# A Mamba layer with an expert layer on one core: the sum that gives dt moves from GpSimd to TensorE and ScalarE, with another order of work in a unit

## The chip, the cores and the metric

The program runs on one core of a Trainium2 chip. The metric is the time of one execution on the device in microseconds. Five engines take part, with the names that the profile uses: PE (TensorE: matmuls, PEld its weight loads), DVE (VectorE), ACT (ScalarE), POOL (GpSimd) and SP, which here only issues DMAs. Each runs its own list of instructions in order, and waits on semaphores for the others.

## The reference

Two sequences of 2048 tokens are looked up in a table of 64 columns a token (a slice of its 512). Then comes one layer, two Mamba blocks (one forward, one backward in time) behind a shared projection and convolution, and after it a layer in which each token goes through one of 32 experts:

```
h = table[ids][:, 192:256]
n0 = layernorm(h) ; proj = (layernorm(n0) * g + b) @ in_w.T ; x0, gate = split(proj) ; act = silu(conv(x0))
for each direction:                       # backward: act flipped in time
    x, z = split(act @ in_w.T) ; x = silu(conv(x))
    dt = softplus(x_dbl[:, :R] @ dt_w.T + dt_b) ; B, C = the rest of x_dbl = x @ xproj_w.T
    state = state * exp(dt * A) + dt * x * B          # 128 channels x 16 states, step by step in time
    y = sum(state * C) + x * D ; y = (y * silu(z)) @ out_w.T
h = h + n0 + (concat(forward, backward) * silu(gate)) @ out_w.T
h = h + relu(relu(n @ W1[e] + b1[e]) @ W2[e] + b2[e])   # n = layernorm(h), e = the best expert of the token
```

All of it is in float32.

## The kernel before

The work is cut into 16 units (`UNITS`): a stretch of 512 tokens (`T`) of one sequence in one direction. Units 0 to 3 are the first sequence forward, 4 to 7 the same backward, 8 to 15 the second sequence. A unit has 128 channels times 16 states. Its state tensor `st` has four quarters (`r`, four states each) of four pieces (`q`, 32 channels by four states on the 128 partitions, 512 tokens), so 16 scans a unit. There is no scheduler: each engine's list is written out by hand, as functions called in loops over the units.

For each quarter of a unit: the input, duS times a row of B, is made by POOL for quarters 0 and 2 (`input_product`, B copied to all partitions by DMA as `repB`) and by DVE for 1 and 3 (B as a PE product in the PSUM bank SHORT, `b_rows`). ACT writes exp(dt * A) for each piece into one of three PSUM banks (`decay`), DVE scans it over time (`scan`, L1483). ACT keeps the last column as `carry` (`keep_last`). POOL multiplies the quarter by C (`by_c`, L493), PE sums its states into the PSUM bank Y (`sum_states`, "the fold", 16 small products a unit). With all four folds done, DVE multiplies Y by z (`y_by_z`, L1489, "y times z"), PE projects (`way_out`), DVE multiplies by the gate (`by_gate`), PE projects again (`partial`), DVE adds to the residual.

Each unit also prepares a later one: PE makes the input of the softplus for unit u + 2 (`pre`, bank PRE), its rows of B and C (`bc`), the convolution of unit u + 3 (`conv`, bank PRE again), z (`zed`, bank ZED). ACT computes the softplus as max(v, 0) + log(1 + exp(-|v|)) in pieces `v_`, `e_`, `l_`; DVE takes the rounding error of 1 + e (`log1p_error`), and dt = v + (l - error). dt and du = dt * x go to DRAM and come back spread over the partitions as `dtS` and `duS`, with B and C likewise.

ACT's silus need another table than exp and log, so they are gathered once a unit into `burst`, with a table load on either side. `between(u, p)` says on ACT and on DVE what is done behind the p-th of the unit's 16 decays or scans; on PE the calls stand in a row in the loop over u. Expert work of eight 512-token blocks is spread over units (`ENDS`, `QUICK`), the last block after the last unit. `add_nought` multiplies by a tile of zeros and adds to Y; it changes nothing in Y, and stands ahead of the folds.

## Time and profile before

| | us |
|---|---|
| median of 3 runs | 614.59 |
| the runs | 611.37, 614.59, 614.71 |
| the profiled execution | 615.69 |
| its span (first to last instruction) | 613.6 |
| mean granted clock of PE | 0.911 of 2.4 GHz |

The profile page gives each engine's busy time as a share of the span. A busy engine is not always the one that others wait for, so the page is read with the views that tell who waited for whom, and by stretches of time. Units can be told apart by the product y times z, which runs once in each.

### The profile page before, as it was taken

What the parts mean: (1) busy time and instruction counts of PE and PEld (TensorE: products, weight loads), DVE (VectorE), ACT (ScalarE), POOL (GpSimd) and SP (SyncE); (2) the same over time, 40 slices, a digit from 0 to 9 for tenths busy, and PEclk for the clock granted to TensorE, in tenths of its full rate; (3) what the DMA queues carried; (4) which work ended last, traced back from release to release, by engine and by line L of the source; (5) the groups of instructions that cost most, each with busy time, mean ns of one, the idle gap of its engine ahead of it and who ended that gap; (6) DMA issues with size and microseconds to landing.
All of it is one profiled execution on the core that took longest, in us unless ns stands there. A gap on an engine that the chain in (4) does not pass through costs nothing.

```text
span 613.6 us, 5803 instructions
## 1 busy us (share of the span) xinstructions
PE 501.8 (82%) x1691; PEld 185.3 (30%) x1691; DVE 492.6 (80%) x606; ACT 359.4 (59%) x636; POOL 510.6 (83%) x186
## 2 busy tenths in 40 slices
PE   2586975778987988888998888888887887888897
PEld 1232321323323232323333332333232323333243
DVE  3445977668979597979899989988998899799941
ACT  1357656366575656656777576747674765354532
POOL 5602878998989799898999999999999999988600
PEclk9788877688899797879999899989999999789999
DMA  6609595976454726574551975297419751900000
GB/s 59 20 5 222 116 211 92 194 181 151 113 132 115 156 76 137 125 154 108 132 137 53 210 183 125 67 192 187 112 59 209 175 121 52 201 14 10 8 2 17
DMA packets 51010, 71.06 MB, mean 116 GB/s; under 512 B 16499, under 2 KB 17443, under 8 KB 50979
## 3 DMA queue, kind: packets, MB, share of 16 engines
q1 hardware_dynamic: 47986, 69.36, 48.9%
q0 software_dynamic: 1024, 1.05, 3.7%
q10 hardware_dynamic: 1968, 0.29, 0.3%
q8 instruction: 13, 0.21, 0.2%
q14 instruction: 19, 0.15, 0.1%
HBM read 60.19 MB, written 10.49 MB: 115 GB/s over the span
## 4 chain that ended last, share of the span: by engine, by line
DVE 25%; PE 23%; POOL 23%; issue 17%; ACT 7%; SPq 2%; DMA 1%; another core or an unknown queue 1%; POOLq 0%; DVEq 0%; ACTq 0%
DVE st L1483 15%; POOL st L493 11%; POOL st L484 8%; PE ps L693 4%; DVE st L1468 4%; PE ps L705 3%; ACT ps L1067 2%; PE ps L793 2%; PE ps L611 2%; PE ps L809 2%; PE ps L726 1%; PE ps L680 1%; POOL l_ L470 1%; POOL dt L473 1%
## 5 line engine op out<-in xcount | busy, mean ns | idle before, releaser
L493 POOL TENSOR_TENSOR st<-st,repC 128x2048 f32<-128x2048 f32 x63 | 284.9, 4529 | 12.4 <-ACT carry L1073 10.8
L1483 DVE TENSOR_TENSOR_SCAN st<-ps,carry,st 128x512 f32<-128x512 f32 x192 | 234.9, 1267 | 20.9 <-ACT ps L1067 9.8
L1067 ACT ACTIVATE ps<-dtS,negA 128x512 f32<-128x512 f32 x256 | 169.6, 680 | 54.0 <-DVE st L1483 50.2
L484 POOL TENSOR_TENSOR st<-duS,repB 128x2048 f32<-128x2048 f32 x30 | 135.8, 4528 | 8.6 <-PE ps L705 8.6
L693 PE MATMUL ps<-Bw,nought 128*128 128x512 f32 x194 | 108.7, 674 | 0.0
L705 PE MATMUL ps<-st,fold 128*32 128x512 f32 x504 | 73.2, 655 | 26.2 <-POOL st L493 26.1
L1483 DVE TENSOR_TENSOR_SCAN st<-ps,zero,st 128x512 f32<-128x512 f32 x64 | 78.7, 1269 | 11.0 <-ACT ps L1067 7.4
L1468 DVE TENSOR_TENSOR st<-duS,ps 128x2048 f32<-128x2048 f32 x33 | 74.9, 2268 | 9.7 <-PE ps L680 6.2
L458 POOL DMA_INDIRECT x<-in_L_tok_ple_table,idx x32 | 30.7, 961 | 40.4 <-DMA dtS<-dt_dram 28.3
L624 PE MATMUL ps<-act,wT 128*128 128x512 f32 x128 | 58.1, 596 | 0.0
L1073 ACT ACTIVATE carry<-st 128x4 f32<-128x4 f32 x48 | 9.7, 203 | 75.7 <-DVE st L1483 75.7
L693 PEld LDWEIGHTS ps<-Bw,nought 128*128 128x128 f32 x194 | 36.8, 210 | 53.5 <-issue 53.5
L680 PE MATMUL ps<-xr,Bw 128*128 128x512 f32 x68 | 38.5, 649 | 4.2 <-DVE st L1468 3.7
L705 PEld LDWEIGHTS ps<-st,fold 128*32 128x32 f32 x504 | 10.3, 112 | 80.7 <-POOL st L493 50.3
L793 PE MATMUL ps<-xfT,w 64*128 64x512 f32 x64 | 33.9, 609 | 0.0
L624 PEld LDWEIGHTS ps<-act,wT 128*128 128x128 f32 x128 | 23.9, 192 | 29.3 <-issue 28.3
L1100 ACT ACTIVATE tall<-ps,b 128x512 f32<-128x512 f32 x32 | 21.8, 681 | 16.6 <-PE ps L793 16.4
L646 PE MATMUL ps<-xr,dtproj 128*128 128x512 f32 x32 | 20.7, 733 | 11.7 <-DVE e_ L1397 6.5
L717 PE MATMUL ps<-zr,wT 128*128 128x512 f32 x32 | 21.1, 745 | 10.0 <-DVE zr L1489 10.0
L638 PE MATMUL ps<-act,wT 128*128 128x512 f32 x32 | 19.9, 708 | 11.2 <-DVE x L1393 6.7
L970 ACT ACT_TABLE_LOAD x17 | 21.8, 1283 | 9.8 <-issue 9.5
L726 PE MATMUL ps<-wT,ga 128*128 128x64 f32 x128 | 20.4, 311 | 8.5 <-DVE ga L1495 8.5
(134 smaller groups left out, 610.0 us busy)
## 6 DMA issues: line engine op xcount, KB each, us to landing
repC<-bc_dram SPq DMA_DIRECT2D x64, 256.0 KB, 7.6
duS<-du_dram SPq DMA_DIRECT2D x60, 256.0 KB, 4.4
dtS<-dt_dram SPq DMA_DIRECT2D x60, 256.0 KB, 7.6
repB<-bc_dram SPq DMA_DIRECT2D x60, 128.0 KB
dt_dram<-dt SPq DMA_DIRECT2D x16, 256.0 KB, 2.2
du_dram<-du SPq DMA_DIRECT2D x16, 256.0 KB, 2.2
bc_dram<-bc_sb SPq DMA_DIRECT2D x16, 64.0 KB
dtS<-dt_dram SPq DMA_DIRECT2D x8, 128.0 KB, 3.2
```

Of the source, the lines that this page charges most:

```text
L458: pool.indirect_dma_start(out=x0[:, t, :], out_offset=None, in_=rows, in_offset=bass.IndirectOffsetOnAxis(ap=idx[:, t:t + 1], axis=0),).th ...
L484: pool.tensor_tensor(st[:, r], duS[:, u % 2], row, ALU.mult).then_inc(sem("dbu_pool"), 1)
L493: pool.tensor_tensor(st[:, r], st[:, r], row, ALU.mult).then_inc(sem("hc_ready"), 1)
L624: mm = pe.matmul(ps[:, bank, :], conv_wT(way(u), k), act_at(u, 6 - k if way(u) else k), start=(k == 0), stop=(k == 3))
L680: pe.matmul(ps[:, SHORT, :], Bw[:, way(u), r, :], x_of(u), start=True, stop=True) \
L693: pe.matmul(ps[:, Y, :], nought[:], flat(Bw[:, 0]), start=start, stop=False, skip_group_check=True)
L705: mm = pe.matmul(ps[32 * q:32 * q + 32, Y, :], fold[:], st[:, r, q], start=False, stop=(r == NR - 1), skip_group_check=True)
L726: mm = pe.matmul(ps[:, SHORT, t * DM:t * DM + DM], ga[:, t * P:t * P + P], wT[:, 14, DM * way(u):DM * way(u) + DM], start=True, stop=True)
L793: pe.matmul(ps[:, bank, :], w1[:, 8 * k:8 * k + 8, :].rearrange("p e h -> p (e h)"), xfT[0:DM, :], start=False, stop=True).then_inc(sem("h ...
L1067: sc.activation(decay_bank(u, r, q), dtS[:, u % 2, q], ACT.Exp, scale=negA[:, way(u), q, r:r + 1]).then_inc(sem("decay_ready"), 1)
L1468: dve.tensor_tensor(st[:, r], duS[:, u % 2], row, ALU.mult).then_inc(sem("dbu_dve"), 1)
L1483: dve.tensor_tensor_scan(st[:, r, q, order], decay_bank(u, r, q)[:, order], st[:, r, q, order], first, ALU.mult, ALU.add).then_inc(sem("sc ...
```

## The change

POOL's two sums for dt (l - error, then v + l) go. PE adds the three tiles in the bank PRE, as products with the identity, with minus the identity (`minus`, a new tile) and with the identity again (`sum_dt`); ACT copies the bank to `dt` (`dt_out`). POOL keeps du = dt * x (`dt_times_x`), now behind its third product with C. The gathers of the second sequence's 16 tiles, before in groups of 8, 4 and 4, are now in groups of 6 (ahead of POOL's constants), 6 and 4. The zeros ahead of the folds go, except those at the start and the end of the program. The order of calls changes in PE's loop and in both `between`, of which a few lines stand here.

```diff
-            def softplus(u):
-
-                pool.wait_ge(sem("sp_l"), u + 1)
-                pool.wait_ge(sem("sp_c"), u + 1)
-                pool.tensor_tensor(l_[:], l_[:], e_[:], ALU.subtract).then_inc(sem("sp_log1p"), 1)
-                pool.wait_ge(sem("sp_log1p"), u + 1)
-                wait(pool, "dt_in_dram", 16 * u)
-                pool.tensor_tensor(dt[:], v_[:], l_[:], ALU.add).then_inc(sem("dt_ready"), 1)
+            def dt_times_x(u):
                 pool.wait_ge(sem("dt_ready"), u + 1)
                 wait(pool, "du_in_dram", 16 * u)
                 pool.wait_ge(sem("x_ready"), u + 1)
...
+            for t in range(TB, TB + 6):
+                gather(t)
             ch.step(pool.memset(fold[:], 0.0))
...
                 by_c(u, 0)
...
-                if 2 < u + 2 < UNITS:
-                    softplus(u + 2)
                 by_c(u, 1)
                 if u + 1 < UNITS:
                     input_product(u + 1, 0)
                 by_c(u, 2)
-                if u == 0:
-                    for t in range(TB + 12, TILES):
-                        gather(t)
-                    softplus(2)
+                if u + 2 < UNITS:
+                    dt_times_x(u + 2)
...
+            def sum_dt(u):
+
+                pe.wait_ge(sem("sp_c"), u + 1)
+                pe.matmul(ps[:, PRE, :], ident[:], l_[:], start=True, stop=False)
+                pe.matmul(ps[:, PRE, :], minus[:], e_[:], start=False, stop=False)
+                pe.matmul(ps[:, PRE, :], ident[:], v_[:], start=False, stop=True).then_inc(sem("dt_ps"), 1)
...
+                if u + 2 < UNITS:
+                    sum_dt(u + 2)
                 if is_unit(u - 1):
-                    add_nought(2)
-                    sum_states(u - 1, 2)
+                    sum_states(u - 1, 3)
...
+            def dt_out(u):
+                sc.wait_ge(sem("dt_ps"), u)
+                wait(sc, "dt_in_dram", 16 * u)
+                sc.activation(dt[:], ps[:, PRE, :], ACT.Copy).then_inc(sem("dt_ready"), 1)
...
                 if p == 8:
+                    if u + 2 < UNITS:
+                        dt_out(u + 2)
...
                 if p == 14:
...
+                    burst(u)
...
+                    if u + 2 < UNITS:
+                        log1p_error(u + 2)
```

`pre` and `conv` of a later unit, which write the bank PRE, now wait for `dt_ready` (ACT's copy) instead of `sp_l` and `sp_c`. DVE's `log1p_error` moves from p = 6 to p = 0, `y_by_z` from p = 3 to p = 4.

Three places show the new order. In these rows stands the line, the operation, out<-in, the shape and the semaphores waited for. POOL from unit 5's product with the first quarter of C to the same of unit 6, before:

```order
L493 TENSOR_TENSOR st<-st,repC 128x2048 [waits carried,scanned,repC_in_1]
L470 TENSOR_TENSOR l_<-l_,e_ 128x512 [waits sp_c,sp_l]
L473 TENSOR_TENSOR dt<-v_,l_ 128x512 [waits dt_in_dram,sp_log1p]
L477 TENSOR_TENSOR du<-dt,xr 128x512 [waits x_ready,du_in_dram,dt_ready]
L493 TENSOR_TENSOR st<-st,repC 128x2048 [waits carried,scanned]
L484 TENSOR_TENSOR st<-duS,repB 128x2048 [waits folded,repB_in_0,duS_in_0]
L493 TENSOR_TENSOR st<-st,repC 128x2048 [waits carried,scanned] x2
L484 TENSOR_TENSOR st<-duS,repB 128x2048 [waits folded,repB_in_0,duS_in_0]
L493 TENSOR_TENSOR st<-st,repC 128x2048 [waits carried,scanned,repC_in_0]
```

The same piece of POOL's list now:

```order
L487 TENSOR_TENSOR st<-st,repC 128x2048 [waits carried,scanned,repC_in_1]
L487 TENSOR_TENSOR st<-st,repC 128x2048 [waits carried,scanned]
L478 TENSOR_TENSOR st<-duS,repB 128x2048 [waits folded,repB_in_0,duS_in_0]
L487 TENSOR_TENSOR st<-st,repC 128x2048 [waits carried,scanned]
L471 TENSOR_TENSOR du<-dt,xr 128x512 [waits x_ready,du_in_dram,dt_ready]
L487 TENSOR_TENSOR st<-st,repC 128x2048 [waits carried,scanned]
L478 TENSOR_TENSOR st<-duS,repB 128x2048 [waits folded,repB_in_0,duS_in_0]
L487 TENSOR_TENSOR st<-st,repC 128x2048 [waits carried,scanned,repC_in_0]
```

The two sums are gone, and du (L477, now L471) stands behind the third product with C instead of the first.

PE from the start of unit 8 (`pre` of unit 10) to the way out of unit 7, before:

```order
L646 MATMUL ps<-xr,dtproj 128x512 [waits sp_c,dtproj_ready,sp_l,x_ready]
L680 MATMUL ps<-xr,Bw 128x512 [waits dbu_dve]
L693 MATMUL ps<-Bw,nought 128x512 x2
L705 MATMUL ps<-st,fold 32x512 [waits hc_ready]
L705 MATMUL ps<-st,fold 32x512 x3
L657 MATMUL ps<-xr,wT 32x512 [waits dbu_dve,x_ready]
L693 MATMUL ps<-Bw,nought 128x512
L705 MATMUL ps<-st,fold 32x512 [waits hc_ready]
L705 MATMUL ps<-st,fold 32x512 x3
L733 MATMUL ps<-ident,xf 128x128 [waits xf_ready]
L733 MATMUL ps<-ident,xf 128x128
L717 MATMUL ps<-zr,wT 128x512 [waits bc_in_sbuf,yz_ready]
```

PE from the same product on, now:

```order
L636 MATMUL ps<-xr,dtproj 128x512 [waits dtproj_ready,dt_ready,x_ready]
L677 MATMUL ps<-xr,Bw 128x512 [waits dbu_dve]
L702 MATMUL ps<-st,fold 32x512 [waits hc_ready]
L702 MATMUL ps<-st,fold 32x512 x3
L654 MATMUL ps<-xr,wT 32x512 [waits dbu_dve,x_ready]
L642 MATMUL ps<-l_,ident 128x512 [waits sp_c]
L643 MATMUL ps<-e_,minus 128x512
L644 MATMUL ps<-v_,ident 128x512
L702 MATMUL ps<-st,fold 32x512 [waits hc_ready]
L702 MATMUL ps<-st,fold 32x512 x3
```

The fold of quarter 2 no longer has zeros ahead of it, and the three sums (L642 to L644) stand between the projection to the rows of B and C (L654) and the fold of quarter 3.

ACT from the last decays of unit 11 into unit 12, before:

```order
L1067 ACTIVATE ps<-dtS,negA 128x512 [waits scanned] x3
L1028 ACT_TABLE_LOAD [waits conv_ps,dbu_dve]
L1028 ACTIVATE xr<-ps,conv_b 128x512 [waits folded]
L1035 ACTIVATE zr<-ps 128x512 [waits z_ps,way_out]
L970 ACT_TABLE_LOAD
L1067 ACTIVATE ps<-dtS,negA 128x512 [waits scanned,dtS_in_0]
L994 ACTIVATE sq<-xc 128x256 [waits centred]
L1041 ACTIVATE v_<-ps,dt_b 128x512 [waits dt_ready,pre_ps]
L1042 ACTIVATE e_<-ps,dt_b 128x512
L1046 ACTIVATE e_<-e_ 128x512 [waits sp_a]
L1067 ACTIVATE ps<-dtS,negA 128x512 [waits scanned] x3
```

ACT's list now, from the table load ahead of unit 11's silus:

```order
L1024 ACT_TABLE_LOAD [waits conv_ps,dbu_dve]
L1024 ACTIVATE xr<-ps,conv_b 128x512 [waits folded]
L1031 ACTIVATE zr<-ps 128x512 [waits z_ps,way_out]
L966 ACT_TABLE_LOAD
L1068 ACTIVATE ps<-dtS,negA 128x512 [waits scanned]
L1106 ACTIVATE moeT<-ps 128x256 [waits moe_ps]
L1068 ACTIVATE ps<-dtS,negA 128x512 [waits scanned,dtS_in_0]
L990 ACTIVATE sq<-xc 128x256 [waits centred]
L1037 ACTIVATE v_<-ps,dt_b 128x512 [waits dt_ready,pre_ps]
L1038 ACTIVATE e_<-ps,dt_b 128x512
L1042 ACTIVATE e_<-e_ 128x512 [waits sp_a]
L1046 ACTIVATE ps<-e_ 128x512 [waits sp_e]
```

The burst (table load, two silus, table load) stands ahead of the sixteenth decay instead of behind it, and the softplus goes on behind exp without decays in between.

## Rows read from the trace of the kernel before

**Rows 1.** the page, busy time, share of the span, instructions of each engine
```profile
PE 501.8 (82%) x1691; PEld 185.3 (30%) x1691; DVE 492.6 (80%) x606; ACT 359.4 (59%) x636; POOL 510.6 (83%) x186
```

**Rows 2.** two stretches: us, PE, PEld, DVE, ACT, POOL busy, PE clock, DMA
```profile
112.40:283.90 171.50, 146.56 (x422) 50.15 (x422) 144.47 (x166) 106.12 (x183) 155.67 (x46) 0.86 0.59 139
283.90:528.70 244.80, 206.98 (x785) 76.37 (x786) 221.37 (x238) 158.15 (x276) 243.15 (x73) 0.97 0.57 134
```

**Rows 3.** POOL's groups from 283.9 to 528.7: busy us, mean ns, idle before
```profile
L493 POOL TENSOR_TENSOR st<-st,repC 128x2048 f32<-128x2048 f32 x32 | 144.6, 4531 | 0.0
...
L470 POOL TENSOR_TENSOR l_<-l_,e_ 128x512 f32<-128x512 f32 x8 | 10.2, 1278 | 0.4 <-DVE e_ L1397 0.4
...
L473 POOL TENSOR_TENSOR dt<-v_,l_ 128x512 f32<-128x512 f32 x8 | 10.1, 1269 | 0.6
```

**Rows 4.** timeline of POOL, 97 to 111: start, duration, what
```profile
101.92 1.29 POOL L470 TENSOR_TENSOR l_<-l_,e_ 128x512 f32<-128x512 f32 x1
103.29 1.28 POOL L473 TENSOR_TENSOR dt<-v_,l_ 128x512 f32<-128x512 f32 x1
```

**Rows 5.** DVE's groups from 283.9 to 528.7
```profile
L1483 DVE TENSOR_TENSOR_SCAN st<-ps,carry,st 128x512 f32<-128x512 f32 x96 | 117.1, 1266 | 10.8 <-ACT carry L1073 9.6 <-POOL st L484 0.9
...
L1468 DVE TENSOR_TENSOR st<-duS,ps 128x2048 f32<-128x2048 f32 x16 | 36.2, 2265 | 0.0
L1489 DVE TENSOR_TENSOR zr<-ps,zr 128x512 f32<-128x512 f32 x8 | 5.5, 691 | 8.0 <-PE ps L705 8.0
...
L1397 DVE SCALAR_TENSOR_TENSOR e_<-ps,e_ 128x512 f32<-128x512 f32 x8 | 5.3, 664 | 0.0
```

**Rows 6.** what DVE waited for from 112.4 to 283.9: us, times, longest
```profile
DVE st L1483 <- ACT ps L1067: 12.9, 5, 3.1
DVE st L1468 <- PE ps L680: 6.2, 4, 2.3
DVE ps L1352 <- issue: 5.4, 3, 2.4
```

**Rows 7.** timeline around the end of unit 1, ACT and DVE
```profile
129.15 1.28 ACT L1028 ACT_TABLE_LOAD   x1
...
133.52 0.43 DVE L1352 TENSOR_REDUCE ps<-x 128x4 f32<-128x256 f32 x1 [1.59 <-issue]
...
136.67 0.69 ACT L1067 ACTIVATE ps<-dtS,negA 128x512 f32<-128x512 f32 x1
...
137.50 1.28 DVE L1483 TENSOR_TENSOR_SCAN st<-ps,carry,st 128x512 f32<-128x512 f32 x1 [3.09 <-ACT ps L1067]
```

**Rows 8.** PE's zeros from 374.4 to 497.8, four units
```profile
L693 PE MATMUL ps<-Bw,nought 128*128 128x512 f32 x48 | 24.1, 611 | 0.0
```

**Rows 9.** timeline of PE: a product at either clock, a fold
```profile
134.66 2.08 PE L693 MATMUL ps<-Bw,nought 128*128 128x512 f32 x2
...
278.80 1.06 PE L705 MATMUL ps<-st,fold 128*32 128x512 f32 x8
...
304.24 1.02 PE L680 MATMUL ps<-xr,Bw 128*128 128x512 f32 x2
```

**Rows 10.** single microseconds, same columns: PE idle, then at work
```profile
398.00:399.00 1.00, 0.00 (x0) 0.00 (x0) 1.00 (x1) 1.00 (x3) 1.00 (x1) 1.00 0.81 266
...
400.00:401.00 1.00, 1.00 (x8) 0.18 (x1) 0.90 (x5) 0.65 (x2) 1.00 (x1) 0.50 1.03 217
...
403.00:404.00 1.00, 0.97 (x2) 0.14 (x2) 0.60 (x2) 1.00 (x2) 1.00 (x2) 1.00 1.07 225
```

**Rows 11.** ACT's group that copies a PSUM bank, 374.4 to 497.8
```profile
L1054 ACT ACTIVATE l_<-ps 128x512 f32<-128x512 f32 x4 | 2.3, 582 | 0.0
```

**Rows 12.** timeline at the seam of units 0 and 1
```profile
97.67 2.04 PE L646 MATMUL ps<-xr,dtproj 128*128 128x512 f32 x2 [6.46 <-DVE e_ L1397]
...
101.52 2.29 DVE L1468 TENSOR_TENSOR st<-duS,ps 128x2048 f32<-128x2048 f32 x1 [2.91 <-issue]
...
112.43 0.69 DVE L1489 TENSOR_TENSOR zr<-ps,zr 128x512 f32<-128x512 f32 x1 [5.08 <-PE ps L705]
```

More of the change, by code:

```diff
@@ L507, in _ @@
                     pool.wait_ge(sem("dt_first_1"), 64)
-                    for t in range(TB, TB + 8):
+                    for t in range(TB + 6, TB + 12):
                         gather(t)
-                    softplus(1)
+                    dt_times_x(1)
                 if 2 in on_pool(u):
@@ L514, in _ @@
                 if u == 0:
-                    for t in range(TB + 8, TB + 12):
+                    for t in range(TB + 12, TILES):
                         gather(t)
-                if 2 < u + 2 < UNITS:
-                    softplus(u + 2)
                 by_c(u, 1)
@@ L642, in pre @@
                 pe.wait_ge(sem("x_ready"), u + 1)
-                wait(pe, "sp_l", u)
-                wait(pe, "sp_c", u)
+                wait(pe, "dt_ready", u)
                 pe.wait_ge(sem("dtproj_ready"), min(u, 1) + 1)
@@ L866, in _ @@
                     logits(u - 2)
+                if u + 2 < UNITS:
+                    bc(u + 2)
+                if u + 2 < UNITS:
+                    sum_dt(u + 2)
                 if is_unit(u - 1):
-                    add_nought(2)
-                    sum_states(u - 1, 2)
+                    sum_states(u - 1, 3)
+                if second:
+                    turn_normed(ENDS[u - 1])
+                if third:
+                    hidden(ENDS[u - 2], 2)
+                if 2 <= u <= CB + 1:
+                    turn_chunk(CB + u - 2)
+                if is_unit(u - 1):
+                    way_out(u - 1)
+                if second:
+                    logits(ENDS[u - 1])
                 if u - 2 in QUICK:
                     turn_choice(u - 2)
-                if u + 2 < UNITS:
-                    bc(u + 2)
-                if third:
-                    hidden(ENDS[u - 2], 2)
+                if is_unit(u) and 2 in on_dve(u):
+                    b_rows(u, 2)
+                if is_unit(u):
+                    skip_product(u)
                 if is_unit(u - 1):
-                    add_nought(1)
-                    sum_states(u - 1, 3)
+                    partial(u - 1)
                 if third:
@@ L925, in _ @@
                         gate_chunk(2, LONG)
+                if third:
+                    experts_out(ENDS[u - 2])
+                if u - 2 in QUICK:
+                    hidden(u - 2, 2)
                 if 2 <= u <= CB + 1:
@@ L928, in _ @@
                 if is_unit(u):
-                    add_nought(1)
                     sum_states(u, 1)
                 if u - 2 in QUICK:
+                    hidden(u - 2, 3)
+                if u - 2 in QUICK:
+                    experts_out(u - 2)
+                if u - 2 in QUICK:
                     turn_back(u - 2)
+                if third:
+                    turn_back(ENDS[u - 2])
                 if second:
@@ L1192, in between @@
                     if u - 2 in QUICK:
+                        hidden_relu(u - 2, 2)
+                    if u - 2 in QUICK:
                         hidden_relu(u - 2, 3)
-                    if u - 1 in ENDS:
-                        choice_out(ENDS[u - 1])
+                    burst(u)
                 if p == 15:
+                    if u - 2 in ENDS:
+                        moe_relu(ENDS[u - 2])
                     if u - 2 in QUICK:
                         moe_relu(u - 2)
-                    burst(u)
                     if u - 1 in ENDS:
@@ L1555, in between @@
                         input_product(u, 2)
+                    if u + 2 < UNITS:
+                        log1p_error(u + 2)
                     if u - 2 in QUICK:
                         best_expert(u - 2)
+                if p == 2:
+                    if norm_b(u) is not None:
+                        norm_newton(norm_b(u))
+                if p == 3:
+                    if 2 <= u <= CB + 1:
+                        start_u2(CB + u - 2)
+                if p == 4:
+                    if u - 1 in ENDS:
+                        normed(ENDS[u - 1])
+                    if is_unit(u - 1):
+                        y_by_z(u - 1)
                     if u - 2 in QUICK:
```

131 lines of the change are left out of this document (49 added, 82 removed).

## The prediction

> **What bounds the kernel now.** The page's busy shares come first: POOL 83%, PE 82%, DVE 80%, ACT 59% of the span [rows 1]. Three engines are close together, so an average decides nothing, and the span has to be cut where the limits change. I cut it at the sixteen products y times z (DVE, one per unit): the first at 112.4 us, the sixth at 283.9, the fourteenth at 528.7. Between them lie five units and eight units [rows 2]; the start and the end are outside.
>
> In the eight units POOL is busy 243.15 of 244.80 us, 30.4 of 30.6 us a unit, and its groups show almost no idle time before them [rows 2, 3]. DVE is busy 27.7 us a unit; of its idle time 8.0 us stands before the eight products y times z, waiting for the last fold, which is POOL's lateness handed on through PE, and 9.6 us before scans that waited for the carry behind ACT's burst [rows 5]. So POOL is the bound there. PE, at 25.9 us a unit, isn't, and part of that is zeros.
>
> In the five earlier units POOL has slack (155.67 of 171.50 us), DVE too (144.47), and a unit still takes 34.3 us [rows 2]. DVE's waits say why: 12.9 us for decays, 6.2 for the rows of B, 5.4 for the norm that waits for z [rows 6]. The timeline around the end of unit 1 shows the first kind: ACT starts its burst (table load, silus, table load) at 129.15, writes the next decay from 136.67, and DVE scans again at 137.50 after 3.09 us of nothing; before that it had stood 1.59 us for the norm [rows 7]. A chain ACT, PE, DVE at the seam of two units is the bound there.
>
> **The change part by part.** *POOL's two sums go.* In the eight units POOL loses eight l - e of 1.278 us and eight v + l of 1.269 [rows 3]; from start to start one takes 1.37 us [rows 4], so 2.7 us a unit go with their gaps, and POOL's floor falls from 30.6 to 27.9 us. It keeps du, moved from behind the unit's first product with C to behind its third. Queued behind du are the product with C of the unit's last quarter and then two inputs; behind SP's store of du stand the loads of duS and dtS and the next repC. The readers of du come 18 us of POOL's work later (four products of 4.53 [rows 3]), so I cost the move at nothing; were that cover gone, a late load would show as POOL or ACT waiting for a DMA.
>
> *PE: six zeros out, three products in.* The zeros took 24.1 us in four units, 6.0 a unit [rows 8]. The three sums per unit have rows of their shape: one product of two passes takes 1.02 us at a granted clock of 1.00, the 2.4 GHz level, and 2.08 at 0.50, the 1.2 GHz level [rows 9]. So 3.1 to 6.2 us come in, and PE's 25.9 us a unit become 23.0 to 26.1, below POOL's 27.9 either way. What counts is where they stand: ahead of the fold for which y times z waits. Count from the last scan of a unit. DVE does a scan (1.27), in every other unit some 0.75 of the norm, its B product (2.27) and the log1p error (0.66) [rows 5]: 4.2 or 4.95 us. PE's projection to the rows of B and C waits for that B product (3.5 or 4.3), then come the sums and the fold of 1.06 [rows 9]. At full clock the fold is done at 8.7 or 9.4 us. DVE gets to y times z, now after five scans instead of four, at 9.3 or, with about 0.9 of norm more, 10.9. So the path is hidden by 0.6 to 1.5 us, and the fold that frees POOL's buffer now stands ahead of the sums.
>
> *The clock.* Without zeros PE idles before the projection, some 3 us in units without expert work. At 398 the trace shows PE idle at 1.00; at 400 it is at work at 0.50; at 403 it has 1.00 again [rows 10]. A fall of that length stretches three products by about 1.5 us, so in about half the units the cover is just used up: I charge 0.4 us a unit on average, 0 if no fall comes. The Trainium skill, "TensorE: Matmul & The Clock Gate", Part 1 (The HAM clock gate), says that the throttled state is the default and that activity releases it; that speaks against taking filler out, and taken to its end it gives the third rival's time instead of the forecast's.
>
> *ACT and DVE.* ACT gets one copy of a bank a unit, 0.58 us by the row of the same shape [rows 11], on an engine with 158.15 of 244.80 us busy [rows 2]; nothing. The rest of the softplus now runs in one piece, five instructions of about 0.6 [rows 11], 3.1 us between the first two decays, under DVE's B product and error of 2.9 [rows 5]; nothing, or 0.2. The burst moves ahead of the last decay. Then DVE has the fourth B product (2.27) and three scans (3.8) to do while ACT runs it, where it had three scans. The plain burst needs two tables of 1.28 and two decays of 0.69 [rows 7] and two silus like the copy: 5.1 us against 6.1 of cover. So the 9.6 us behind the carry in the eight units [rows 5] should go. In the early units the burst lasts 7.5 us (129.15 to 136.67 [rows 7]), 8.9 with a decay on either side, against 6.1 plus 0.8 of norm: about 2.1 us stay, where 3.09 and 1.59 were [rows 7]. The wait for the rows of B should go too, since the burst is a scan earlier and a zero of 1.0 to 2.1 us ahead of it is gone.
>
> *Gathers.* Six of sixteen later ones move to where POOL waits for dt anyway, and four leave the end of unit 0. But the same seam gets a new wait: PE's projection of unit 3 waited 6.46 us for the log1p error and ran at the low clock [rows 12]; now three sums and ACT's copy stand in between, 6 to 7 us at that clock, and DVE's B product of unit 1 (2.91 us late now) and POOL's du of unit 2 come 4 to 5 us later. Against that the 5.08 us before the first y times z go [rows 12]. Net 0, between -5 and +4.
>
> **The sum**, against the profiled execution's 615.69 us (613.6 and 2.1 outside):
> - to 112.4: 0;
> - five units: DVE's 144.5 busy plus 5 x 2.3 of wait (the 2.1 and 0.2 of small ones) makes 156.0, from 171.5: -15.5;
> - eight units: 27.9 of POOL plus 0.4 for the clock and 0.4 for handing over between POOL and DVE (27.7), 28.7 each, 229.6 from 244.8: -15.2;
> - the end: zeros gone from unit 14, the chain of the last experts as it is: -1.
>
> That gives 584.0. The profiled execution stood 1.1 above the median of 614.59, so I say **583 us**.
>
> **The rivals.** *Everything fits:* no fall of the clock is felt, POOL's eight units take 28.0 (-20.8), the early ones 30 (-21.5), the start gives 4, the end 2: 48 less, 566 us. For it: DVE's waits at the seams all have one cause. Against: POOL at 27.9 and DVE at 27.7 would have to work through each other's products without one wait.
>
> *Half of it:* the early units stay, because PE, with a granted clock of 0.86 [rows 2], still ends its seam late, and the eight units give 15: 599. For it speaks that PE was busy 146.56 of these 171.50 us. If the start loses its 4 as well, 603.
>
> *The clock stays low*, the one on the other side. If PE idles at every seam and then has 0.50 for the whole of projection, sums and fold, these take 10.2 instead of 5.1 us and end at 13.7 or 14.4 us, 3.5 to 4.4 late at y times z, and the way out behind it adds 0.8. A unit is then 27.7 + 4.8 = 32.5: +15 in eight units and, with 2.3 of burst on 28.9, 36.0: +8.5 in five, so 637 us. It decides from 2.9 us (30.6 - 27.7) of lateness a unit. Against: by 403 the trace has the full level again, after work at the low one [rows 10], and the change leaves PE 23 us of work a unit. A milder form of it, or zeros that held more than I see, ends at no change, 614.
>
> *The sums don't leave POOL's path*: had du to wait for ACT's copy each unit, POOL would stand still and nothing be won. The copy comes at the ninth scan, du behind the twelfth; I leave this to the no-change case.
>
> **How the numbers follow.** Forecast (575 to 592) 0.50; everything fits (below 575) 0.18; half of it (592 to 608) 0.16; no change (608 to 621) 0.09; slower 0.07. 1% is 6.1 us, about what a measurement of this kernel tells from no change: faster 0.84, same 0.09, slower 0.07. The range leaves out the last two and a little at the bottom: 563 to 607.
>
> **What would show it.** POOL still above 95% busy in the eight units with a unit at 28 to 29 us; no wait of scans for the carry there; early units near 31 with the waits for rows of B gone; PE's clock lower than 0.97 in the middle, in short falls. Wrong if y times z waits more than 2 us a unit for the fold, or if PE waits long in front of the sums; then the sums on PE cost what POOL gave.

## The result: 600.1 us, and the profile after

The changed kernel took **600.1 us** (median of nine runs, 595.5 to 601.5), the kernel before in the same comparison 614.5 (ten runs). The ratio is 0.976, 95% interval 0.973 to 0.979: faster by 14.4 us, where 31.5 were forecast and 583 us. The time lies inside the range, but less than half of the gain came. The profiled execution was a quick one, 595.5 us with a span of 593.7; another one of the same kernel, at 600.0, stands as "changed, again" in the table below.

The page's busy line, to be read against [rows 1]: POOL's busy time fell by the 38 us of its sums, PE's by 39.

```profile
PE 463.1 (78%) x1601; PEld 174.2 (29%) x1601; DVE 489.7 (82%) x607; ACT 371.6 (63%) x651; POOL 472.7 (80%) x156
```

The span, cut again at the products y times z: start, five units, eight units, the last two units, the tail. The second and third answer to [rows 2].

```profile
0.00:115.65 115.65, 74.72 (x189) 30.21 (x189) 65.20 (x121) 60.92 (x112) 63.60 (x55) 0.88 0.66 105
115.65:270.18 154.53, 122.16 (x393) 41.51 (x394) 144.42 (x167) 110.67 (x187) 142.38 (x37) 0.91 0.63 141
270.18:503.21 233.03, 192.48 (x726) 70.75 (x725) 220.65 (x233) 162.82 (x281) 223.79 (x56) 0.91 0.64 147
503.21:558.55 55.34, 42.22 (x183) 16.43 (x183) 51.45 (x66) 27.60 (x52) 42.88 (x11) 0.81 0.22 46
558.55:593.70 35.15, 31.50 (x112) 15.26 (x112) 7.98 (x23) 9.61 (x19) 0.00 (x0) 0.74 0.03 8
```

Before, these five took 112.4, 171.5, 244.8, 56.7 and 28.2. So the five early units gave 17.0 (forecast 15.5), the eight units 11.8 (forecast 15.2) and the last two 1.4, while the start lost 3.2 and the tail 7.0. Up to 1.9 of the start is the mark itself: y times z now stands one scan (1.27) and the log1p error (0.66) later in its unit. TensorE's granted clock is 0.91 in the eight units, 0.97 before, and 0.74 in the tail.

POOL's groups in the eight units answer to [rows 3]: both sums are gone and du is left. Idle time, none before, stands ahead of the products with C: 9.2 us, for the carry and for scans that come late.

```profile
L487 POOL TENSOR_TENSOR st<-st,repC 128x2048 f32<-128x2048 f32 x32 | 144.6, 4521 | 9.2 <-ACT carry L1074 6.7 <-DVE st L1488 2.5
L478 POOL TENSOR_TENSOR st<-duS,repB 128x2048 f32<-128x2048 f32 x16 | 72.4, 4528 | 0.0
L471 POOL TENSOR_TENSOR du<-dt,xr 128x512 f32<-128x512 f32 x8 | 10.2, 1278 | 0.0
```

DVE's groups there, against [rows 5]: DVE's scans wait no longer for the carry (9.6 us before), but y times z still waits 6.2 for the last fold (8.0 before).

```profile
L1488 DVE TENSOR_TENSOR_SCAN st<-ps,carry,st 128x512 f32<-128x512 f32 x96 | 117.6, 1267 | 1.6 <-ACT ps L1068 1.3
...
L1494 DVE TENSOR_TENSOR zr<-ps,zr 128x512 f32<-128x512 f32 x8 | 5.5, 686 | 6.2 <-PE ps L702 6.2
```

What DVE waits for in the five early units, against [rows 6]: decays 3.1 instead of 12.9, and the rows of B aren't among the waits.

```profile
DVE st L1488 <- ACT ps L1068: 3.1, 3, 1.1
DVE ps L1356 <- issue: 2.8, 3, 2.1
DVE ps L1377 <- ACT lnrs L997: 2.3, 4, 0.6
```

The end of unit 1, against [rows 7]: 2.13 and 1.08 us of idle DVE, 3.2 together, where 1.59 and 3.09 stood.

```profile
132.41 0.43 DVE L1356 TENSOR_REDUCE ps<-x 128x4 f32<-128x256 f32 x1 [2.13 <-issue]
...
133.40 1.28 ACT L966 ACT_TABLE_LOAD   x1
...
135.42 2.46 DVE L1488 TENSOR_TENSOR_SCAN st<-ps,carry,st 128x512 f32<-128x512 f32 x2 [1.08 <-ACT ps L1068]
```

Where y times z still waits, one seam of the eight units shows: PE's timeline from 404 to 416 and the DVE row that ends the chain. The durations of [rows 9] tell the clock.

```profile
404.59 1.94 PE L702 MATMUL ps<-st,fold 128*32 128x512 f32 x8 [2.44 <-POOL st L487]
...
408.70 1.91 PE L654 MATMUL ps<-xr,wT 128*32 128x512 f32 x2
410.54 2.08 PE L642 MATMUL ps<-l_,ident 128*128 128x512 f32 x2
...
415.31 1.07 PE L702 MATMUL ps<-st,fold 128*32 128x512 f32 x8
...
416.44 0.69 DVE L1494 TENSOR_TENSOR zr<-ps,zr 128x512 f32<-128x512 f32 x1 [2.04 <-PE ps L702]
```

PE stood 2.44 us for POOL's product ahead of the third fold, where two zeros stood before. Then fold, projection and sums run at the half clock (1.94 for 1.07, 1.91 for 1.02, 2.08 for 1.12), the full level is back for the last fold, and DVE has waited 2.04. In the seam before it the third fold keeps the full level, and the half clock follows the wait ahead of the projection:

```profile
374.81 1.07 PE L702 MATMUL ps<-st,fold 128*32 128x512 f32 x8 [1.09 <-POOL st L487]
377.98 1.89 PE L654 MATMUL ps<-xr,wT 128*32 128x512 f32 x2 [2.10 <-DVE st L1473]
379.79 2.08 PE L642 MATMUL ps<-l_,ident 128*128 128x512 f32 x2
```

Seven seams of the eight units have a projection and sums, and five of them fall: two behind a wait ahead of the third fold (2.44 and 2.46 us), three behind one ahead of the projection (1.45, 2.10 and 2.39). Their products take 1.5 to 5 us longer a seam than at the full level. A wait of 2.54 us ahead of the third fold at 289 is followed by no fall. In the five early units the projection waits 2.6 to 4.3 us each time, and each time a part of the work behind it has the half clock. PE's two kinds of wait in the eight units, ahead of all folds and ahead of the projection:

```profile
PE ps L702 <- POOL st L487: 17.4, 11, 2.5
PE ps L654 <- DVE st L1473: 8.3, 6, 2.4
```

The tail is the same thing, longer. PE's timeline, and single microseconds there (against [rows 10]; column PEclk is third from the end):

```profile
552.02 0.44 PE L730 MATMUL ps<-ident,xf 128*128 128x128 f32 x2
555.38 3.12 PE L940 MATMUL ps<-st,fold 128*32 128x512 f32 x8 [2.92 <-DVE st L1668]
...
571.41 3.76 PE L690 MATMUL ps<-Bw,nought 128*128 128x512 f32 x4
```

```profile
553.00:554.00 1.00, 0.00 (x0) 0.00 (x0) 1.00 (x3) 0.28 (x1) 0.48 (x1) 1.00 0.00 0
...
555.00:556.00 1.00, 0.62 (x2) 0.21 (x3) 1.00 (x3) 0.00 (x0) 0.00 (x0) 0.50 0.30 71
...
574.00:575.00 1.00, 1.00 (x3) 0.25 (x2) 0.00 (x0) 0.00 (x0) 0.00 (x0) 0.50 0.00 0
575.00:576.00 1.00, 1.00 (x6) 0.54 (x4) 0.00 (x0) 0.00 (x0) 0.00 (x0) 0.99 0.00 0
```

PE idles 2.92 us ahead of the last folds and then has 0.50, the 1.2 GHz level, for 20 us.

At the start, ACT's first two tiles of tall (the turned input that everything later needs) came 7.6 us later. The row of before was there to be read, and the prediction didn't use it:

```profile
27.52 1.57 ACT L1010 ACTIVATE tall<-ps,ln_b,ln_g 64x512 f32<-64x512 f32 x2 [7.43 <-remote]
```

and after:

```profile
35.14 1.57 ACT L1006 ACTIVATE tall<-ps,ln_b,ln_g 64x512 f32<-64x512 f32 x2 [14.39 <-remote]
```

PE had turned the input by 21.9. POOL issued its last gather of the head at 31.42, before at 23.81: the wait ends 2.8 us after that gather's own end, in both of these traces.

### The profile page after: what moved, and what is told of

It reads as the page before. It is cut to its first block, busy times and chain, and to the rows that moved or that the text cites. A ratio compares the mean times of both kernels' runs of the same rounds, so it can differ in the third digit from the quotient of the medians.

```text
span 593.7 us, 5579 instructions
## 1 busy us (share of the span) xinstructions
PE 463.1 (78%) x1601; PEld 174.2 (29%) x1601; DVE 489.7 (82%) x607; ACT 371.6 (63%) x651; POOL 472.7 (80%) x156
## 4 chain that ended last, share of the span: by engine, by line
DVE 35%; PE 31%; issue 12%; POOL 10%; ACT 8%; another core or an unknown queue 2%; ACTq 1%; DVEq 0%; POOLq 0%
DVE st L1488 21%; POOL st L487 7%; DVE st L1473 7%; PE ps L615 4%; PE ps L654 3%; PE ps L714 3%; PE ps L789 2%; POOL st L478 2%; PE ps L702 2%; PE ps L642 2%; ACT ps L1068 2%; PE ps L690 2%; PE ps L590 2%; PE ps L677 2%
## 5 line engine op out<-in xcount | busy, mean ns | idle before, releaser
L702 PE MATMUL ps<-st,fold 128*32 128x512 f32 x504 | 71.5, 641 | 28.0 <-POOL st L487 27.9
L615 PE MATMUL ps<-act,wT 128*128 128x512 f32 x128 | 58.1, 596 | 0.3 <-ACT act L1012 0.3
L654 PE MATMUL ps<-xr,wT 128*32 128x512 f32 x32 | 23.7, 833 | 28.1 <-DVE st L1473 28.1
L789 PE MATMUL ps<-xfT,w 64*128 64x512 f32 x64 | 37.0, 660 | 0.0
L642 PE MATMUL ps<-l_,ident 128*128 128x512 f32 x30 | 26.6, 983 | 4.9 <-DVE e_ L1401 4.9
L714 PE MATMUL ps<-zr,wT 128*128 128x512 f32 x32 | 20.8, 737 | 10.2 <-DVE zr L1494 10.2
L590 PE MATMUL ps<-tall,wT 128*128 128x512 f32 x32 | 17.3, 666 | 14.7 <-ACT tall L1006 14.7
L471 POOL TENSOR_TENSOR du<-dt,xr 128x512 f32<-128x512 f32 x15 | 19.2, 1277 | 9.3 <-ACT dt L1055 9.3
L1365 DVE TENSOR_REDUCE ps<-sq 128x4 f32<-128x256 f32 x16 | 6.5, 409 | 22.5 <-ACT sq L990 22.0
```

The costliest lines, as they stand in the source:

```text
L615: mm = pe.matmul(ps[:, bank, :], conv_wT(way(u), k), act_at(u, 6 - k if way(u) else k), start=(k == 0), stop=(k == 3))
L642: pe.matmul(ps[:, PRE, :], ident[:], l_[:], start=True, stop=False)
L654: pe.matmul(ps[0:2 * NS, LONG if u == 1 else SHORT, :], wT[:, 15, 2 * NS * way(u):2 * NS * way(u) + 2 * NS], x_of(u), start=True, stop=Tru ...
L702: mm = pe.matmul(ps[32 * q:32 * q + 32, Y, :], fold[:], st[:, r, q], start=False, stop=(r == NR - 1), skip_group_check=True)
L714: pe.matmul(ps[:, SHORT, :], wT[:, 12 + way(u), :], z_of(u), start=True, stop=True) \
L789: pe.matmul(ps[:, bank, :], w1[:, 8 * k:8 * k + 8, :].rearrange("p e h -> p (e h)"), xfT[0:DM, :], start=False, stop=True).then_inc(sem("h ...
```

## The experiments

Two theories stood against each other first: that the missing 17 us are **the clock**, lost where the zeros stood, and that they are **the order or the sums**, which would not give what was forecast. The gathers came in as a third when the stretches showed the start. Kernels of one group ran on one chip, beside the kernel before (612.4 to 615.8 us). Stretches are those of the profiled execution, in the order of the section above; zeros change no result.

| kernel | us | ratio to before, 95% | start | five | eight | two | tail | clock |
|---|---|---|---|---|---|---|---|---|
| before | 614.5 | 1 | 112.4 | 171.5 | 244.8 | 56.7 | 28.2 | 0.911 |
| changed | 600.1 | 0.976, 0.973 to 0.979 | 115.7 | 154.5 | 233.0 | 55.3 | 35.2 | 0.884 |
| changed, again | 598.1 | 0.974, 0.970 to 0.979 | 116.6 | 154.9 | 234.9 | 56.0 | 35.8 | 0.871 |
| zeros in the tail | 593.0 | 0.962, 0.956 to 0.969 | 115.1 | 153.0 | 233.0 | 54.5 | 28.2 | 0.903 |
| all zeros back | 582.2 | 0.949, 0.945 to 0.952 | 119.4 | 151.3 | 227.2 | 56.0 | 28.2 | 0.977 |
| zeros ahead of the projection | 586.5 | 0.958, 0.954 to 0.963 | 117.1 | 150.2 | 227.4 | 54.8 | 28.4 | 0.937 |
| zeros at the seam and tail | 581.8 | 0.951, 0.944 to 0.958 | 117.8 | 152.7 | 226.6 | 54.2 | 28.2 | 0.964 |
| zeros in rounds 2 to 13, tail | 584.7 | | 118.8 | 151.7 | 226.4 | 54.5 | 28.3 | 0.964 |
| sums alone | 618.4 | 1.011, 1.004 to 1.017 | 107.4 | 174.4 | 250.5 | 56.4 | 28.2 | 0.952 |
| sums alone, late copy | 604.6 | 0.985, 0.982 to 0.989 | 107.7 | 165.5 | 246.3 | 54.0 | 28.2 | 0.962 |
| order alone | 606.7 | 0.989, 0.982 to 0.996 | 113.0 | 158.1 | 247.0 | 55.3 | 35.0 | 0.819 |
| burst last again | 621.1 | 1.015, 1.009 to 1.021 | 116.8 | 175.9 | 242.7 | 55.0 | 28.5 | 0.881 |
| burst alone | 610.4 | 0.997, 0.994 to 1.001 | 110.5 | 169.1 | 245.0 | 54.7 | 28.2 | 0.941 |
| sums and burst | 624.3 | 1.014, 1.010 to 1.018 | 106.3 | 173.3 | 257.8 | 54.0 | 28.2 | 0.948 |
| sums and burst, late copy | 618.7 | 1.008, 1.005 to 1.011 | 107.0 | 169.3 | 257.1 | 54.0 | 28.2 | 0.943 |
| gathers late, all zeros | 572.7 | 0.933, 0.926 to 0.940 | 106.9 | 151.7 | 228.2 | 56.0 | 28.2 | 0.967 |
| gathers late alone | 589.0 | 0.952, 0.948 to 0.957 | 107.9 | 156.2 | 233.1 | 55.3 | 35.1 | 0.894 |
| gathers late, zeros at seam and tail | 575.4 | 0.934, 0.930 to 0.939 | 108.3 | 156.2 | 226.6 | 54.2 | 28.2 | 0.957 |
| the same, half the head | 567.6 | 0.919, 0.915 to 0.924 | 103.8 | 151.9 | 226.5 | 54.1 | 28.2 | 0.966 |

The kernel before without its zeros stands in the text alone, by its median.

### The zeros

**The changed kernel again.** No edit.

> The changed kernel itself, for comparison on the same chip. Both theories: ratio 0.97 to 0.98 against the kernel before.

598.1 us (595.4 to 600.0): the result repeats, tail included.

**Three zeros ahead of the last folds.**

```diff
             turn_normed(before)
+            add_nought(3)
             for q in range(NQ):
```

> The changed kernel with three zeros ahead of the very last folds, where PE stood idle for 2.9 us before its clock fell to 0.50 for 21 us. Theory clock: the end lost its 7 us to that one gap, so the zeros keep the level up and the time falls by about 6 to 7 us against the changed kernel. Rival, order: the end is longer because the new order left more work to it, and three zeros give nothing (0 to 1 us).

593.0 us (584.6 to 596.7), 5.1 less than the changed kernel beside it by the medians, 7 by the ratios. The tail goes from 35.8 to 28.2 us; PE's timeline there has the zeros in the gap and the folds at 2.25:

```profile
550.16 2.74 PE L690 MATMUL ps<-Bw,nought 128*128 128x512 f32 x6
553.25 2.25 PE L941 MATMUL ps<-st,fold 128*32 128x512 f32 x8 [0.34 <-DVE st L1669]
```

**All six zeros a unit back.**

```diff
+                    add_nought(2)
                     sum_states(u - 1, 2)
...
+                    add_nought(1)
                     sum_states(u - 1, 3)
...
+                    add_nought(2)
                     sum_states(u, 0)
...
+                    add_nought(1)
                     sum_states(u, 1)
```

> The changed kernel with all zeros put back where they stood before. Theory clock: the granted clock rises from 0.88 to 0.92 or more, the end gets its 7 us back and the waits for the fold ahead of y times z (6 us in eight units) shrink: 8 to 10 us faster than the changed kernel. Rival, work: PE then has 6 us more a unit, about 29 of 29, becomes the bound, and the time is the changed kernel's or up to 15 us longer.

582.2 us (580.7 to 583.9): 16.0 less than the changed kernel on the same chip, nearly twice what the theory of the clock had asked for, with runs within 3.2 us. The stretches of the five and the eight units, with the clock third from the end, and all that POOL waits for in the eight:

```profile
119.41:270.68 151.27, 137.17 (x452) 49.55 (x452) 144.03 (x167) 111.01 (x187) 140.94 (x36) 1.00 0.62 141
270.68:497.84 227.16, 217.24 (x822) 83.54 (x822) 220.21 (x234) 163.31 (x281) 225.75 (x57) 0.99 0.66 152
```

```profile
POOL st L487 <- ACT carry L1078: 1.4, 4, 0.4
```

POOL is busy 225.75 of 227.16 us, 28.2 a unit: its floor is reached once TensorE keeps its clock. PE does 25 us more work there than in the changed kernel, and the stretch is 6 us shorter.

**Two zeros ahead of the projection only.**

```diff
                 if u + 2 < UNITS:
+                    add_nought(2)
                     bc(u + 2)
```

> The changed kernel with two zeros in each unit ahead of the projection to the rows of B and C, where PE waits for DVE's product. Theory clock: the falls at the seams of the units go, the waits ahead of y times z with them: 4 to 6 us faster than the changed kernel; the end as in the changed kernel. Rival, work: the zeros push the sums back by 1 to 2 us and nothing is won, 0 to 5 us slower.

586.5 us, from 579.7 to 592.2, 11.6 less than the changed kernel where 4 to 6 were expected. The middle is as good as with all zeros, though the waits ahead of the folds are still there; only the projection's are gone, and y times z is not among DVE's waits:

```profile
PE ps L702 <- POOL st L487: 15.1, 14, 2.5
PE ps L654 <- DVE st L1474: 1.3, 5, 0.3
```

The granted clock of the eight units is 0.95 there. The tail, unfilled, was 28.4 in its profile, though PE stood as long ahead of the last folds as in the changed kernel:

```profile
546.32 3.13 PE L941 MATMUL ps<-st,fold 128*32 128x512 f32 x8 [2.92 <-DVE st L1669]
```

So after the same wait the full clock comes back behind the folds in some executions and 20 us later in others, which fits the width of these runs.

**The three zeros of the seam, and three in the tail.** The zeros ahead of the unit's first and second fold stay out.

> The changed kernel with half of its zeros: the three at the seam, ahead of the third and fourth fold of the unit before, and three in the tail; the three ahead of the unit's first and second fold stay out. If what costs time is the fall of the clock at the seam, ahead of the projection and the sums, these do nearly as well as all six: 579 to 585 us, eight units 227 to 229. If the clock needs the zeros all over the unit, eight units stay at 231 to 233 and the time at 587 to 594, as with the tail alone.

581.8 us (580.3 to 584.4): half of the zeros do as much as all (0.951 and 0.949 of before). Those of the tail alone gave 0.962, so the three at the seam are worth 7 us by the ratios, 11 by the medians. They stand ahead of the folds, and those of the run before ahead of the projection: the eight units take as long with either (226.6 and 227.4), and the five early ones, where the long waits are the projection's, 152.7 and 150.2. So neither wait alone is the one that counts.

**Zeros in rounds 2 to 13, and three in the tail.**

```diff
+                    if 2 <= u < 14:
+                        add_nought(2)
                     sum_states(u - 1, 2)
```

(and so at the other three.)

> The changed kernel with the zeros back in the rounds of units 2 to 13 alone and three zeros in the tail, none at the first seam and none in the last two units. If the zeros buy the clock where TensorE idles in the middle, and at both ends only cost their own time, the start returns to 115 to 117 (from 119.4), the middle stays at 378 us and the last two units at 54.5 (from 56.0): 575 to 580 us. If the clock of the start or of the last units needs them as well: 582 to 590.

584.7 us (578.0 to 588.1, four runs), too wide for a ratio. The last two units took 54.5 as expected, but the start stayed at 118.8: its length hangs on something else than zeros. Up to that mark its lists are those of the changed kernel and of the one with zeros in the tail, whose profiles have 115.1 to 116.6 there, so some 3 us at the start can be one execution against another, and the 3.2 above too.

**The kernel before without its six zeros.**

```diff
-                    add_nought(2)
                     sum_states(u - 1, 2)
```

(and so at the other three.)

> The kernel before with the six zeros a unit left out and nothing else changed. If the zeros' worth is the clock that TensorE gets for them wherever they stand, this costs time in the kernel before as well: the tail's 7 us at least, and a part of the 9 that the middle lost in the changed kernel, 621 to 632 us, clock of the span at least 0.04 lower than before's. If the zeros are only needed in the new order, where the sums stand ahead of the fold, and the kernel before has GpSimd as its bound and hides a lower clock: 610 to 618, no change.

610.8 us, ratio 0.994 (0.990 to 0.999), though the granted clock fell from some 0.93 to between 0.84 and 0.86. In the old order the zeros bought nothing that POOL and the burst didn't hide: the worth of a filler can't be read from the kernel that has it.

### The sums, the order, the burst

**The sums alone**, in the old order with its zeros.

```diff
+            sum_dt(u + 2)        # PE, ahead of add_nought(2) and sum_states(u, 0)
+            dt_out(u + 2)        # ACT, at p == 8
-            softplus(u + 2)      # POOL
+            dt_times_x(u + 2)    # POOL, behind by_c(u, 2)
```

> The kernel before, with its order and its zeros, and only the two sums of dt moved from GpSimd to three products of TensorE and a copy of ScalarE. If the sums alone give what the prediction took from GpSimd's floor, the eight units lose 10 to 15 us and the five early units stay near 171: 597 to 606 us. If the new order is what lets GpSimd's gain through (because y times z, the burst and the rows of B end the unit in the old one), 608 to 616 us.

618.4 us: slower than either theory said. ACT's longest wait and POOL's, in the eight units:

```profile
ACT dt L1060 <- PE ps L645: 40.0, 8, 6.3
POOL st L487 <- ACT carry L1079: 25.4, 8, 6.2
```

ACT stands 5 us a unit before the sums, since the log1p error is still at the seventh scan there, and all that is queued behind the copy is late.

**The same with the copy three scans later** (at p == 11).

> The kernel before with the two sums moved, as in the run of the sums alone, but ScalarE's copy of dt three scans later in the unit. In that run ScalarE stood 40.0 us of the eight units in front of that copy, because the log1p error stands at the seventh scan in the old order. If that stand was what ate GpSimd's gain, it goes now and the eight units fall from 250.5 to 230 to 238: 598 to 606 us. If GpSimd then waits for the carry behind the burst in the old place all the same, the eight units stay at 240 to 246: 608 to 615.

604.6 us. The time lies where the first theory had it, but for another reason: the start and the early units gain, the eight units don't (246.3), as the second said. POOL and DVE wait there for the carry behind the burst (from 282 to 530 us):

```profile
POOL st L487 <- ACT carry L1079: 20.1, 11, 3.9
DVE st L1495 <- ACT carry L1079: 9.6, 4, 2.4
```

**The order alone**: the changed kernel without zeros, with POOL keeping l - e and v + l behind its first product with C.

> The changed kernel, its order and its missing zeros, but GpSimd keeps l - e and v + l. By the prediction's steps the eight units go back to GpSimd's 30.4 to 30.6 us a unit (243 to 246, from 234 in the changed kernel) and the five early units keep most of their gain (155 to 162): 605 to 615 us. If GpSimd isn't the bound of the changed kernel's eight units because the lower clock is, 597 to 602, within 1% of the changed kernel.

606.7 us; eight units 247.0, POOL busy 244.82 of them. So neither half moves the eight units (246.3 and 247.0), and both together take them to 233 to 235, or 227 with zeros: two bounds lay one behind the other.

**The burst last again** in the changed kernel.

```diff
-                    burst(u)      # end of p == 14
...
+                    burst(u)      # in p == 15, behind moe_relu
```

> The changed kernel with ScalarE's burst back behind the last decay of the unit. By the prediction's count of cover (5.1 or 7.5 us of burst under 3.8 us of scans in place of 6.1) the scans wait for the carry or the decays again: 1.5 to 3.5 us more in each of five early units, and 0 to 1.3 in each of eight, so 606 to 624 us. If the early units' gain comes from elsewhere (the error and the projection a scan earlier), 597 to 603, no change against the changed kernel.

621.1 us, 21 to 23 worse than the changed kernel: 21 in the five early units and 8 to 10 in the eight, while its tail kept the clock. The early units lose more than was expected (1.5 to 3.5 us each), and not ahead of the scans: DVE's norm waits at the seam again:

```profile
DVE ps L1356 <- issue: 22.3, 5, 6.5
```

**The burst early alone**, in the kernel before.

> The kernel before with one line moved: ScalarE's burst ahead of the last decay of the unit, zeros, sums and all else as they were. If the place of the burst is what freed the five early units, they lose 5 to 12 us here as well, while the eight units stay with GpSimd at 243 to 246: 602 to 610 us. If it needs the projection and the error a scan earlier too, or the burst then waits for TensorE, 611 to 620, no change or slower.

610.4 us, no change; the five early units take 169.1 (171.5 before). **With the sums**, at p == 8 and with the late copy:

> The kernel before with the two sums moved to TensorE and ScalarE and with the burst ahead of the last decay, gathers, zeros and the rest of the order as they were. Each of the two alone gave nothing (618.4 and 610.4 us). If they hold one another up (GpSimd freed, but waiting for the carry behind the burst), together they give 10 to 16 us in the eight units: 594 to 604 us. If the gain needs the error and the projection a scan earlier as well: 608 to 618.

> The same with the burst ahead of the last decay as well. If the burst's place is the second lock, the eight units reach 228 to 234 and the five early ones 165 to 170: 592 to 600 us. If it gives nothing here either, the same time as the run with the late copy alone, within 4 us, and what frees the seam is the log1p error and the projection a scan earlier.

624.3 and 618.7 us, slower both and outside what either theory said. DVE's longest wait in the eight units of the last one is for the decays behind the burst, which itself waits for PE:

```profile
DVE st L1495 <- ACT ps L1073: 22.2, 7, 4.6
ACT L1029 <- PE ps L616: 9.6, 5, 2.1
```

So the early burst is worth 21 us in the new order, and costs 14 in the old one with the sums (618.7 from 604.6). What in the rest of the new order makes the difference isn't shown: the error, the projection, z and pieces of the expert work all moved, and no run separates them.

### The gathers

**All zeros, and the sixteen later gathers late.**

```diff
-            for t in range(TB, TB + 6):
-                gather(t)
...
-                    for t in range(TB + 6, TB + 12):
+                    for t in range(TB, TB + 8):
...
-                    for t in range(TB + 12, TILES):
+                    for t in range(TB + 8, TILES):
```

> The changed kernel with all its zeros back (582.17 us, first y times z at 119.4), and the sixteen later gathers put back late: eight where GpSimd waits for dt of unit 1, eight behind the first product with C. If the early gathers give the start what the prediction allowed them (up to 5 us for the wait ahead of the first y times z), this costs 1 to 5: 583 to 587 us. If six gathers at the head and six behind dt hold GpSimd's first products up instead, the start gets back 2 to 4 us: 578 to 580.

572.7 us: 9.5 less, more than either theory said; the first y times z comes at 106.9, from 119.4.

**Only that, without zeros.**

> The changed kernel as it is, without zeros, and only the sixteen later gathers back behind dt of unit 1 and the first product with C. If the gathers' place costs the start by itself, whatever the clock does, the first y times z comes 7 to 10 us earlier than in the changed kernel (106 to 109, from 115.7 to 116.6) and the time is 588 to 592 us, from 598 to 600. If the gain was there only with the zeros, 595 to 600.

589.0 us: 9.1 and 11.1 less than the two medians of the changed kernel, 13 to 15 by the ratios. The term doesn't hang on the clock.

**Gathers late, zeros at seam and tail.**

> The changed kernel with the gathers late, the three zeros at the seam and three in the tail. If the start and the clock are two separate terms, they add up: 581.8 less 9 to 12, 570 to 573 us. If the zeros at the seam already hide a part of what the gathers' place costs: 575 to 580.

575.4 us: 6.4 less than with the zeros alone by the medians, but the kernel before took 615.8 beside it and 612.4 beside the other; by the ratios, 0.951 and 0.934, it is 10. By the ratios, then, the two terms add up; the median alone lies at the second theory's lower end, so a part hidden by the zeros isn't ruled out. In the profiles 3.5 of the 9.5 us at the start went back in the five early units (156.2, from 152.7), most of it in unit 1.

**The same, with eight of the head's sixteen gathers behind tall.**

```diff
-            for t in range(TB):
+            for t in range(TB // 2):
                 gather(t)
...
             pool.iota(ranki[:], ...).then_inc(sem("consts"), 1)
+            pool.wait_ge(sem("uT_ready"), 2)
+            for t in range(TB // 2, TB):
+                gather(t)
```

> As the one with gathers late, three zeros at the seam and three in the tail, and of the sixteen gathers at the head only eight stay there: the other eight wait until ScalarE has written its first two tiles of tall. If it is the gathers' transfers beside which ScalarE stands still ahead of those tiles (from about 20 to 27.5 us with sixteen at the head, to 35 with twenty-two), the tiles now come at 18 to 24, and 3 to 7 us go: 564 to 569 us. If ScalarE waited for something else, or the later eight stop it at its next step instead: 570 to 574.

567.6 us (564.4 to 574.9), the best of all, 7.8 less. ACT writes tall at 20.83, released by PE's transpose:

```profile
20.83 1.57 ACT L1012 ACTIVATE tall<-ps,ln_b,ln_g 64x512 f32<-64x512 f32 x2 [1.86 <-PE ps L575]
```

With 22, 16 and 8 gathers at the head, tall starts at 35.1, 27.5 and 20.8 us. That ACT stands still while the head's gathers run, and goes on earlier when there are fewer of them, is shown; what it waits for isn't, since the trace names only a remote releaser. Not every gather holds it: in this run the eight moved ones go out from 22.67 to 32.4 us, and ACT works on beside them.

## Why the prediction was wrong, by its steps

**POOL's floor: right.** 27.9 us a unit were forecast, and 28.3 with the handing over; POOL is busy 223.79 us in eight units, 28.0 each, and with the zeros a unit lasts 28.4. That du moves for nothing held too: POOL waits for no DMA there.

**Burst, error, rows of B: right in kind.** The carry and the rows of B left DVE's list of waits, and the softplus in one piece costs nothing that shows. Early units of 31.2 were forecast and 30.9 came, but this closeness is partly luck: with the zeros back a unit takes 30.3, so the wait left over was sized too long, and the clock, priced at nothing there, took up most of the difference.

**The clock: wrong, the main step.** The prediction charged it 0.4 us a unit in the eight units, 3.2 in all, nothing in the five early ones, and let the zeros of the end go as a gain of 1. The zeros put back are worth 16.0 us: in the profiles 3 to 4 in the five units, 6 to 8 in the eight and 7 to 8 in the tail, less some 3 that the start lost. What failed is the size and a part of the place. Ahead of the projection, where the prediction saw PE idle, falls do follow. But PE also waits for POOL ahead of the third fold, and the fall at 400 of [rows 10] had been one of these:

```profile
399.59 1.94 PE L705 MATMUL ps<-st,fold 128*32 128x512 f32 x8 [2.65 <-POOL st L493]
```

The prediction let a fall stretch three products by 1.5 us, in half the units; 1.5 to 5 us were measured, in five seams of seven. That is more than the cover of 0.6 to 1.5 us that it had counted: y times z comes 0.9 to 2.0 late in four of them, and 9.2 us of new idle time on POOL go with it (1.4 with the zeros). At the full clock the count of cover was good (1.8 us of wait ahead of y times z in eight units with zeros). The prediction's own sign, more than 2 us a unit ahead of y times z, stayed out: that wait is 0.8 a unit. In the tail, where PE waits 2.92, no other engine covers it: 7 us. So the third rival was at work, in a milder form and in some of the seams, with 2.0 us of lateness at most where it had 3.5 to 4.4 in all.

The Trainium skill, "TensorE: Matmul & The Clock Gate", Part 1 (The HAM clock gate), says that the throttled state is the default and that activity releases it. The trace agrees as far as that 0.50 follows the waits of 2.44 and 2.92 us; it differs in the tail, where PE is recorded as busy from 556 us on and the full level is back only at 575, and the measurement decides.

**The end: wrong,** as part of the same: -1 forecast, +5.6 measured (last two units -1.4, tail +7.0).

**The gathers: net 0 forecast, +3.2 measured, by two terms that were each mis-sized.** The new order brings the first y times z to 107.9 if the gathers are late, 4.5 us ahead of before although the mark lies later; the six early gathers put it back to 115.7, 7.7 us in the profiles and 9 to 11 in the medians. The prediction priced them by POOL's own idle time. What they hold up is ACT, whose 7.43 us of remote wait in the trace of before ended with the last gather of the head.

**The sum.** Without the clock's 16 us the forecast of 583 is met (582.2), but by luck, with errors that cancel: the start is 7 us longer there than forecast, the five units 4.7 and the eight 2.4 shorter. With the gathers late too it is 572.7.

Open stays why the same wait of 2.92 us in the tail was followed by 20 us of half clock in four profiles (two of the changed kernel, the order alone, the gathers late alone) and by some 3 us in two (zeros ahead of the projection, burst last again), and what ACT waits for at the start.

## What to carry to other kernels

Take filler out only where the trace shows no wait of TensorE longer than the ones you mean to risk, and look for these waits at every product that hangs on another engine and in every stretch, the ends included, not only at the step you moved: here three zeros at the seam and three in the tail are worth 14 to 16 us (ratio 0.974 to 0.951). When one engine's bound is lifted, look for the second one right behind it before pricing the gain; sums and order gave nothing in the eight units apart, and 10 to 18 us together. A transfer moved into idle time has to be priced by who stands still beside it, on every engine, not by the queue that issues it.

## What the runs showed of the hardware

- Once fallen, TensorE's clock stayed at 0.50 from 555 to 575 us with PE busy 1.00 of each microsecond from 556 on; after a wait of the same 2.92 us in another execution it was back behind the folds (3.13 us). In all four profiles with the long fall the full level is back within 1.5 us of the end of the four zeros that the program still has there (571.41 to 575.17 in the changed kernel).
- Waits of PE of 1.45 to 2.46 us were followed by a fall in the eight units, and one of 2.54 was not.
- ACT stood 14.39 us while POOL's gathers ran, and the one product that it waits for by the program, PE's turning of the input, had been done by 21.9 us. The Trainium skill, "Runtime: NRT & Kernel Launch", Instruction fetch mechanics, says that each engine gets its instructions in blocks over a DMA queue of its own while it runs; whether such a block is what ACT waited for, no run here shows, and the trace of the changed kernel has no packet of an instruction queue from 5 to 44 us.
